# A Mamba and MoE block on one core: z's projection moved to the convolution's bank, state copies moved to ScalarE, routing hits moved to VectorE, a new prologue order

**Trace summary.** The page is one execution under the profiler, slowest core; times in us unless marked ns, Lnnn a source line. Parts: engine busy times, 40 slices in busy tenths (PEclk is TensorE's granted clock), DMA queues, the critical chain, the costliest instruction groups (busy, mean ns, idle before and its releaser), DMA issues.

```text
span 2343.9 us, 59357 instructions
## 1 busy us (share of the span) xinstructions
PE 2207.3 (94%) x16272; PEld 2029.2 (87%) x16272; DVE 2185.2 (93%) x2921; ACT 1641.6 (70%) x3169; POOL 2009.6 (86%) x1624
## 2 busy tenths in 40 slices
PE   6878999999999999999999999999999999999887
PEld 6768898889889988988988998898898889889776
DVE  7969999999999999999989999999999999999996
ACT  6567777777777777777767777777777777777553
POOL 0268899999999998999888999899989989999985
PEclk8889999999999999999999999999999999999999
DMA  7531222223222322323222232223223232211311
GB/s 225 191 105 51 73 71 66 55 53 104 52 67 70 86 51 51 91 52 80 70 66 55 52 105 55 67 70 84 49 52 91 55 80 71 63 42 36 91 41 20
DMA packets 115319, 170.48 MB, mean 73 GB/s; under 512 B 26994, under 2 KB 102770, under 8 KB 106804
## 3 DMA queue, kind: packets, MB, share of 16 engines
q1 hardware_dynamic: 87412, 138.07, 17.7%
q0 software_dynamic: 27648, 29.38, 9.0%
HBM read 137.63 MB, written 33.96 MB: 73 GB/s over the span
## 4 chain that ended last, share of the span: by engine, by line
PE 47%; DVE 17%; issue 15%; POOL 10%; ACT 4%; DVEq 1%; ACTq 1%; POOLq 0%; DMA 0%
PE ps_m L1349 12%; PE ps_hT L1439 11%; DVE hy L1815 10%; PE ps_m L1362 8%; POOL bm L740 6%; PE ps_x L1242 6%; DVE hy L1828 4%; PE ps_q L1319 4%; PE ps_q L1278 2%; PE ps_x L1252 2%; DVE tg L1737 1%; POOL out L716 1%; ACT ps_a L1062 1%; PE ps_q L1311 1%; ACT th L886 1%
## 5 line engine op out<-in xcount | busy, mean ns | idle before, releaser
L1828 DVE SCALAR_TENSOR_TENSOR hy<-ps_hT,c_t,hy 128x512 f32<-128x512 f32 x1024 | 749.4, 732 | 44.5 <-PE ps_hT L1439 43.4
L740 POOL TENSOR_TENSOR bm<-duT,big 128x1024 f32<-128x1024 f32 x256 | 665.2, 2600 | 12.9 <-DVE hy L1815 8.4
L740 POOL TENSOR_TENSOR bm<-big 128x1024 f32<-128x1024 f32 x256 | 662.5, 2588 | 6.7 <-DVE hy L1815 3.3
L1439 PE MATMUL ps_hT<-cst,hy 128*128 128x128 f32 x4096 | 627.8, 276 | 38.4 <-DVE hy L1815 35.6
L1349 PE MATMUL ps_m<-xbT,wmoe 128*128 128x160 f32 x4096 | 624.1, 300 | 10.4 <-ACT gs L935 5.7
L1815 DVE TENSOR_TENSOR_SCAN hy<-ps_a,state,bm 128x512 f32<-128x512 f32 x480 | 613.6, 1278 | 3.1 <-ACT ps_a L1062 1.3
L1815 DVE TENSOR_TENSOR_SCAN hy<-ps_a,bm 128x512 f32<-128x512 f32 x480 | 584.6, 1218 | 18.5 <-ACT ps_a L1062 11.6
L1349 PEld LDWEIGHTS ps_m<-xbT,wmoe 128*128 128x128 f32 x4096 | 573.2, 190 | 17.3 <-issue 12.8
L1439 PEld LDWEIGHTS ps_hT<-cst,hy 128*128 128x128 f32 x4096 | 477.3, 141 | 114.6 <-issue 79.2
L1062 ACT ACTIVATE ps_a<-big,negA 128x512 f32<-128x512 f32 x480 | 327.7, 691 | 96.3 <-DVE hy L1815 94.0
L1062 ACT ACTIVATE ps_a<-dT,negA 128x512 f32<-128x512 f32 x480 | 327.3, 691 | 59.9 <-DVE hy L1815 55.5
(11 more groups left out here) (193 smaller groups left out, 2982.8 us busy)
## 6 DMA issues: line engine op xcount, KB each, us to landing
big<-bT_d SPq DMA_DIRECT2D x64, 1024.0 KB, 4.9
wmoe<-in_w12T SPq DMA_DIRECT2D x64, 256.0 KB, 3.5
wmoe<-in_w3T SPq DMA_DIRECT2D x64, 128.0 KB, 3.4
xnP<-xnT_d SPq DMA_DIRECT2D x64, 128.0 KB, 4.5
xnE<-xnT_d SPq DMA_DIRECT2D x60, 128.0 KB, 2.1
out<-ygT POOLq DMA_DIRECT2D x60, 128.0 KB, 3.2
taps<-taps_d SPq DMA_DIRECT2D x8, 768.0 KB, 4.5
big<-in_x SPq DMA_DIRECT2D x8, 512.0 KB, 6.0
```

What stands on the lines that cost most here:

```text
L740: eng.tensor_tensor(bm[j % 2][:], duT[it.uu % 2][:, 2 * half:2 * half + 2, :], bbc[:, bass.ds(it.q % 2, 1), n, :].broadcast_to([P, 2, H]), ...
L1439: ins = eng.transpose(ps_hT[tt % 2][:, e * P:(e + 1) * P], h[n % 2][:, e, tt * P:(tt + 1) * P], ident)
L1828: eng.scalar_tensor_tensor(out=y[par][:, tt, :], in0=ps_hT[tt % 2][:, :], scalar=c_t[par][:, tt, bass.ds(it.q * NPI + n, 1)], in1=y[par][: ...
```

**Timings so far.**

| what | value |
|---|---|
| median of 3 runs | 2351.19 us (2346.94 to 2352.62) |
| the profiled execution's own time | 2345.65 us |
| its span in the trace | 2343.9 us |
| busy share: PE, DVE, POOL, ACT | 94%, 93%, 86%, 70% |
| scans on DVE (L1815), mean of one | 1218 and 1278 ns |
| additions of states on DVE (L1828), mean of one | 732 ns |
| state copies on POOL (L698) | 256 copies, mean of one 420 ns |

**Reference program.**

```python
# x: (4, 1024, 256); E = 512 channels, N = 16 states; once forward, once on the flipped sequence
xi, z = split(xn @ in_w)                       # projection
xi = silu(conv4(xi) + conv_b)                  # causal convolution of 4 taps
dt, Bm, Cm = split(xi @ xproj_w)
delta = softplus(dt @ dt_w + dt_b)
h = exp(delta * A) * h + (delta * xi) * Bm     # scan over time, 512 x 16 states
y = einsum(h, Cm) + xi * Dp
out += (y * silu(z)) @ out_w
# experts: slot = expert * C + position; buf.at[slot].set(xf[token]); silu(g) * u; out.at[token].add(weight * yb)
```

**Change tried.** Five things are done. The projection of z goes to bank `ps_x` in place of `ps_q`; it waits for `c_done`, and the next tile's `xi_in` waits until z has been read. No exponential goes to `ps_x` any more. The copies of the scan's last column (`save`) and of the convolution's halo go from GpSimd to ScalarE. The products of hits and weights go from GpSimd to VectorE. The prologue's order is new on all engines, with the second unit's first tile (`next_xi`, `next_conv`) now ahead of the loop; step numbers in the loop are new.

```diff
-PE_AT = dict(zlast=3, xi=-6, conv=(-1, 0), proj=3, v=6, c=5, y=17, z=8, turn=13, out=(15, 15), slots=1,
-             gate=(7, 9, 12, 14), up=(7, 11, 14, 15), down=(18, 18, 20, 20), rows=22)
-ACT_AT = dict(zlast=4, xi=-5, conv=(-3, 0), tanh=1, proj=5, c=6, abs=7, softplus=7, log=8, y=20, z=9, turn=13,
-              out=16, slots=5, gate=(9, 10, 13, 15), half=(9, 10, 13, 15), down=22, rows=23, third=9, logset=3)
-DVE_AT = dict(zlast=5, u2=2, delta=7, z=9, up=(8, 12, 14, 16))
-POOL_AT = dict(halo=3, du=(5, 7), gated=6, hidden=(5, 7, 8, 9), gather=-6, accum=9, scatter=12)
+PE_AT = dict(zlast=6, xi=-6, conv=(-1, 0), proj=2, v=6, c=4, y=17, z=9, turn=13, out=(14, 14), slots=1,
+             gate=(7, 10, 11, 12), up=(7, 11, 13, 14), down=(18, 19, 20, 20), rows=22)
+ACT_AT = dict(halo=2, save=(5, 10, 14, 19), zlast=7, xi=-3, conv=(-3, -3), tanh=2, proj=5, c=6, abs=7,
+              softplus=8, log=8, y=19, z=9, turn=13, out=16, slots=3, gate=(9, 11, 12, 14),
+              half=(9, 11, 12, 15), down=22, rows=23, logset=3)
+DVE_AT = dict(zlast=7, u2=1, delta=9, z=9, up=(9, 11, 13, 15))
+POOL_AT = dict(halo=7, du=(6, 7), gated=5, hidden=(5, 7, 8, 9), gather=-6, accum=8, scatter=12)
...
-        def ex_of(s):
-
-            return ps_x if s == ACT_AT["third"] else ps_a[s % 2]
...
@@ GpSimd: weights, move_halo and save taken out
-            def weights(half, k):
...
-                    eng.tensor_tensor(to_add[n % 2][:, :, SR:2 * SR], hit[n % 2],
...
-            def save(it, n):
-
-                held(scan_done, it.g * 16 + (4 * n + 4 + SCAN0))
-                col = H - 1 if DIR[it.uu] == 0 else 0
-                eng.tensor_copy(state[:, bass.ds(it.q * NPI + n, 1), :],
-                                h[n % 2][:, :, col:col + 1].rearrange("p e a -> p a e")).then_inc(saved, 1)
...
@@ ScalarE
-                eng.activation(sz[:], ps_q[:, :], ACT.Tanh, scale=0.5).then_inc(tz_done, 1)
+                eng.activation(sz[:], ps_x[:, :], ACT.Tanh, scale=0.5).then_inc(tz_done, 1)
...
+            def next_xi():
+                xi_out(DIR[1], TT)
+
+            def next_conv(i):
+                conv_now(DIR[1], TT, i)
...
+            def save(it, n):
+
+                held(scan_done, it.g * 16 + (4 * n + 4 + SCAN0))
+                col = H - 1 if DIR[it.uu] == 0 else 0
+                eng.activation(state[:, bass.ds(it.q * NPI + n, 1), :].rearrange("p a e -> p (a e)"),
+                               h[n % 2][:, :, col:col + 1].rearrange("p e a -> p (e a)"), ACT.Copy).then_inc(saved, 1)
+
+            def move_halo(d, ps):
+
+                held(tap, ps + 1)
+                tail, head = xi[:, :, P:P + HALO], xi[:, :, 0:HALO]
+                src, dst = (tail, head) if d == 0 else (head, tail)
+                eng.activation(dst, src, ACT.Copy).then_inc(halo, 1)
...
@@ TensorE
+            def next_xi():
+
+                xi_in(DIR[1], TT, None, TT - 1)
+
+            def xi_in(d, ps, gated=None, used=None):
                 eng.wait_ge(xnp_in, (ps - TT) * 16 + 16)
-                eng.wait_ge(c_done, ps)
-                if scanned is not None:
-                    eng.wait_ge(scan_done, scanned)
+                eng.wait_ge(c_done, ps if used is None else used)
+                if gated is not None:
+                    eng.wait_ge(sz_done, gated)
...
             def z_in(d, es, pro):
                 eng.wait_ge(xne_in, es * 16 + 16)
-                if pro:
-                    eng.wait_ge(d_done, es + (2 * TT + 1))
-                else:
-                    eng.wait_ge(last_sz, es - (ITERS - 2 * TT - 1))
-                eng.wait_ge(o_sb, es)
+                eng.wait_ge(c_done, es + (2 * TT + 1) if pro else ITERS)
+                eng.wait_ge(sz_done, es)
                 for k in range(KD):
-                    ins = eng.matmul(ps_q[:, :], xnE[:, k, :], in_w[d][:, k, E:2 * E],
+                    ins = eng.matmul(ps_x[:, :], xnE[:, k, :], in_w[d][:, k, E:2 * E],
...
-            def yg_turn(es):
+            def yg_turn(es, pro):
                 eng.wait_ge(sz_done, es + 1)
+                eng.wait_ge(o_sb, es)
+                if pro:
+                    eng.wait_ge(d_done, es + (2 * TT + 1))
+                else:
+                    eng.wait_ge(last_sz, es - (ITERS - 2 * TT - 1))
                 eng.wait_ge(yg_done, es + 1)
...
@@ VectorE, hits
                     eng.wait_ge(s_hit, n + 1)
-                    eng.tensor_tensor(to_add[n % 2][:, :, 0:SR], hit[n % 2], per_token(token1[:, t0:t0 + TG], SR),
-                                      ALU.mult).then_inc(s_token, 1)
+                    eng.tensor_tensor(to_add[n % 2][:, :, 0:SR], hit[n % 2], per_token(token1[:, t0:t0 + TG], SR), ALU.mult)
+                    eng.tensor_tensor(to_add[n % 2][:, :, SR:2 * SR], hit[n % 2], per_token(wt[:, k, t0:t0 + TG], SR),
+                                      ALU.mult).then_inc(s_addend, 1)
...
@@ VectorE, silu_z
-                eng.scalar_tensor_tensor(out=sz[:], in0=sz[:], scalar=1.0, in1=ps_q[:, :], op0=ALU.add,
+                eng.scalar_tensor_tensor(out=sz[:], in0=sz[:], scalar=1.0, in1=ps_x[:, :], op0=ALU.add,
...
```

More of the change, by code:

```diff
@@ L254, in mixed_block @@
             sem("s_fold"), sem("s_crow"), sem("s_places"), sem("s_cum"), sem("s_dif"), sem("s_exp"), sem("s_slot"))
-        s_in_row, s_hit, s_token, s_weight, s_added = (sem("s_in_row"), sem("s_hit"), sem("s_token"), sem("s_weight"),
-                                                       sem("s_added"))
+        s_in_row, s_hit, s_addend, s_added = sem("s_in_row"), sem("s_hit"), sem("s_addend"), sem("s_added")
         s_table, s_tabst = sem("s_table"), sem("s_tabst")
@@ L336, in due, with begun @@
             return (before, now, after)[1 - step // STEPS] if step % STEPS == s else None
+        def begun(it):
+            return isinstance(it.g, int) and it.g == 0
         def first_g(b, uu):
@@ L514, in _ @@
             load_x(3)
+            load_w(0)
             load_router()
-            load_w(0)
+            load_expert(0)
             load_x(4)
+            load_x(5)
             store_turned(0)
-            load_x(5)
+            load_expert(1)
+            load_x(6)
+            load_expert(2)
+            load_x(7)
             store_turned(1)
-            load_x(6)
-            load_x(7)
+            store_b(0, 0, 0)
+            load_expert(3)
             store_turned(2)
[L524 to L539, removed]
             load_expert(4)
             load_expert(5)
-            store_rows(4)
-            load_base(1)
+            store_turned(3)
+            store_rows(0)
+            load_base(0)
+            store_rows(1)
+            store_turned(4)
+            store_zero(xf_d)
+            store_turned(5)
+            store_zero(out)
+            store_rows(2)
+            load_base(1)
+            load_w(1)
+            store_rows(3)
+            store_rows(4)
+            first_pro()
+            store_b(0, 1, 1)
+            store_taps(0, taps)
+            store_turned(6)
+            load_expert(6)
+            store_rows(5)
+            load_expert(7)
+            store_turned(7)
             store_taps(1, taps1)
[L545 to L548, removed]
             store_b(0, 2, 2)
-            store_turned(7)
-            store_rows(5)
-            load_expert(6)
+            store_rows(6)
+            store_rows(7)
             store_table()
-            store_rows(6)
-            load_expert(7)
-            store_rows(7)
             store_b(0, 3, 3)
@@ L627, in zero_halo @@
                 eng.memset(xi[:, :, 0:HALO] if d == 0 else xi[:, :, P:P + HALO], 0.0).then_inc(halo0, 1)
[L629 to L634, removed]
             def make_du(uu, q, ps, i):
@@ L675, in _ @@
             eng.wait_ge(s_const, 16)
-            def weights(half, k):
[L678 to L682, removed]
-                    eng.tensor_tensor(to_add[n % 2][:, :, SR:2 * SR], hit[n % 2],
-                                      wt[:, k, t0:t0 + TG].rearrange("p (t a) -> p t a", a=1).broadcast_to([P, TG, SR]),
-                                      ALU.mult).then_inc(s_weight, 1)
             make_taps(0, taps)
-            weights(0, 0)
-            weights(0, 1)
             make_taps(1, taps1)
-            weights(1, 0)
-            weights(1, 1)
-            def save(it, n):
-                held(scan_done, it.g * 16 + (4 * n + 4 + SCAN0))
-                col = H - 1 if DIR[it.uu] == 0 else 0
-                eng.tensor_copy(state[:, bass.ds(it.q * NPI + n, 1), :],
-                                h[n % 2][:, :, col:col + 1].rearrange("p e a -> p a e")).then_inc(saved, 1)
             def gather_rows(g):
@@ L749, in iteration @@
                         product(now, j)
[L750 to L753, removed]
                     near = [2 * j, before, now, after]
@@ L769, in iteration @@
                     if it and it.pro:
-                        d = DIR[(it.uu + 1) % UNITS]
-                        move_halo(d, it.g + TT)
```

(150 more changed lines are left out.)

**Outcome.** The edit saved 2.4% of the run time.

The changed kernel takes 2294.32 us (median of 4 runs, 2290.79 to 2297.79) against 2349.35 us before (the three runs above and a fourth); the medians differ by 55 us. The ratio is 0.9755, with a 95% interval of 0.9739 to 0.9771, so the kernel is some 2.4% faster.

What follows compares the result with a forecast made beforehand. VectorE was taken to set the loop's pace, with only its idle time to win. The sum was 2351 - 18 (delta) - 8 (prologue) = 2325 us, with copies almost nothing and hits zero; range 2296 to 2353 us.

Steps and rivals of the forecast that it cites:

- VectorE sets the pace: In the loop, VectorE is busy 572.58 us of 600, so at most 27.4 us of each 600, about 4.6%, can be won.
- The later delta: In the loop, delta moves from step 7 to 9, removing much of 12.7 us log wait per 600; counted 18 us.
- The additions of states: In the loop, they wait 12.1 us in 600 for TensorE; named among VectorE's idle time, with no gain counted.
- VectorE hardly waits for GpSimd: In the loop, that wait is 0.6 us in 600, so taking state copies from GpSimd alone is worth almost nothing.
- The prologue gives back 8 us: First scans wait 10.8 us for exponentials; doing the next tile's xi ahead of the loop returns about 8 us.
- Strongest way to the other side: In the loop, late exponentials cost VectorE 0.7 us per iteration, giving 2370 us; slower by over 0.3% had chance 0.15.

**Why the prediction was right in direction and too small.**

The main cause: VectorE, whose work stays the same (2185.2 us before, 2184.5 us after), stands still 47 us less, because two waits that came back in every iteration are gone. One is delta's wait for softplus's logarithm, 45.2 us over the loop: delta now comes two steps later, at a place where VectorE would otherwise wait for TensorE. With delta and softplus's exponential alone put back at their old steps, the changed kernel took 2347.6 us, 53 us more than 2294.3 us. The other is the wait of an iteration's first addition of states for TensorE, 10.8 us of 600 before and none after: the output projection and an expert's matmul come a step earlier, so that a turn of states stands ahead of the convolution. Besides, GpSimd had to be relieved: with the small copies alone put back on it the changed kernel took 2320.5 us, 26 us more. The two runs together lose more than the whole gain of 55 us, so these are not terms that add up. For the copies it was shown that they are worth their time only where the rest is in place: moved alone in the kernel before, they gained nothing (2351.5 us against 2352.2).

Point by point:

- **"VectorE sets the pace and only its idle time can be won."** Its idle time did bound the gain, but that VectorE alone sets the pace isn't shown. The span lost 47.8 us, VectorE's idle time 47.1 and TensorE's 49.7, with the work of both unchanged. In the changed kernel 33.7 us of VectorE's waits in the loop are for TensorE, which in turn starts the next tile's xi when VectorE has read z. So each of the two waits for the other.
- **"The later delta no longer waits for the logarithm; of 46 us at stake, 18 count, since some comes back."** The mechanism is right. Over the loop 45.2 us of delta's waits went, and 22.8 us came back at the products with up and of z, which leaves 22.4 us. That 18 came so near is in part luck, as nothing was given for how much would come back. Nor is 22.4 us the price of delta's step: with the old step 53 us were lost, of which only 7.5 us in 600 were delta's own wait. The product with up waited 15.0 us in 600 in place of 4.2, as delta's 0.7 us no longer lay in the time that TensorE needs from z to up.
- **The additions of states, which waited 12.1 us in 600 for TensorE, got no term.** This is the step that failed. The prediction named this wait as one of the two that make up most of VectorE's idle time, put it at nothing in its sum, and gave no reason. Over the loop it fell from 43.1 to 17.4 us, by 25.7 us; in 600 us, the first addition of an iteration lost its 10.8 us, and the others rose from 1.2 to 3.8. With delta's 22.4 us that makes 48.1 us, close to the 49.3 us by which the loop from first to last scan shortened; of the 29 us by which the forecast gain of 26 us fell short, this term is the largest part. The new steps of the output projection and the expert's matmuls removed it: with the old ones (and their readers' on ScalarE and VectorE) alone put back, 7.3 us in 600 returned at just this addition, while with delta or the copies put back none did.
- **"VectorE hardly waits for GpSimd, so the copies are worth almost nothing by themselves."** True of the kernel before: with only the copies moved it took 2351.5 us against 2352.2. What it missed is that the other gains need this one: in the changed kernel the copies on GpSimd make the scans wait for its products 11.3 us in 600 in place of 0.9. A wait of 0.6 us in the old profile did not show how near GpSimd was, at 547.6 us busy of 600, to being waited for once other waits had gone.
- **"The prologue gives back 8 us."** Wrong. The wait for exponentials, 10.8 us, fell to 0.4 us, but the first scan started at 136.05 us after 136.26. It now waits 4.8 us for GpSimd's product, which waits for the load of B, and the last tile's delta starts 1.8 us later than before. Over the profiled runs, first scans started at 135.5 to 136.8 us with the old prologue (3 kernels) and at 132.8 to 136.6 us with the new one (5 kernels), so the prologue, with the routing hits' move in it, is worth about 1 us and its scatter is larger than that. The first iteration of the loop, 33.0 us before and 31.9 us after, gained another 1 us.
- **"Strongest way to the other side: exponentials late with two banks and five more copies."** It did not come: from 600 to 1200 us the waits of the changed kernel name no scan that waited for an exponential. The four copies of an iteration take ScalarE 4 x 0.19 us, not the 0.42 us each that GpSimd's rows gave as a bound. For a copy of 4 elements within SBUF, the Trainium skill's "VectorE: DVE Perf Modes", section on the TRN2 errata, has 224 cycles plus the elements at 1.2 GHz, which gives an estimate of 190 ns; the trace agrees, with 194 ns.

What z's new bank does could be shown by what the old one costs. In the kernel before, TensorE stood ahead of z's matmuls in 56 iterations, 0.4 to 0.8 us each, until VectorE had read delta from the bank that they shared, 29.5 us in all; in the changed kernel it does not stop there. With z back in the old bank, its steps moved on by one or two and all else as changed, the kernel took 2551 us: TensorE stood 2.2 us an iteration until delta had been read from that bank, ScalarE up to 5.4 us for z, and the next scans up to 3.6 us for their exponentials. That a late item holds up everything behind it agrees with the Trainium skill's "PSUM — Partial Sum Buffer", section "Engine vs sequencer instructions", by which ScalarE, VectorE and GpSimd take their queues strictly in order, and matmuls start in program order. Of the 4.0 us that an iteration lost, some 1.8 us are z's matmuls at a lower clock (see the last section). The kernel before with a later delta and z in the old bank took 2427.6 us, though delta's wait was gone. So with the steps that were tried the late delta could not be had without the new bank; whether other steps would have done it was not tried.

What the new steps of the expert's matmuls are worth in time stays open. The changed kernel with the old ones took 2438 us, because the old steps of the gate fell on ScalarE's new block of xi and convolution and made exponentials late (24.4 us in 600); that is a collision of old with new, and no measure of the steps alone.

**What to carry to other kernels.**

Count the idle time of the busiest engines by what ended it, give each of these waits a term with a reason, a zero too, and look for what would wait next. An engine that is busy over 90% of the time and is hardly waited for today may be waited for as soon as other waits go, as GpSimd was here, so relief that measures nothing alone can be worth 1% in company. Where two engines wait for each other, work put into the time in which one waits anyway costs little, as delta's 0.7 us did here. A buffer shared by two stages fixes their order in every engine's list, and giving one stage another bank may be worth most for the steps that it sets free; here that was not measured by itself. In lists that run in order, moving delta back by two steps, and the exponential ahead of it by one, cost 2.3% here, so steps are changed and measured as a set.

**What was not expected of the hardware.**

With z in the old bank of the changed kernel TensorE's clock fell once an iteration. Before z it had stood still for 0.56 and then 2.15 us, with four short transposes between; then z's four matmuls took 3.65 us, against 1.88 us in the changed kernel. The view by windows gives the granted clock (third from the end) of that stretch as 0.55, near the lower of the two levels, 1.2 GHz of 2.4, and as 1.00 ahead of it and behind it. So after these stops TensorE lost some 1.8 us more. Shorter stops left no such mark: in the kernel before, z's matmuls took 1.96 us after a stop of 0.65 us, and in the kernel before with the later delta, a single stop of 1.84 us was followed by a granted clock of 1.00 in the next 3.4 us.

```profile
1030.00:1040.80 10.80, 8.18 (x62) 7.17 (x60) 10.56 (x14) 8.38 (x16) 10.25 (x7) 1.00 0.30 61
1040.80:1044.60 3.80, 3.71 (x6) 1.69 (x7) 1.77 (x2) 0.00 (x0) 3.64 (x3) 0.55 0.00 0
1044.60:1056.00 11.40, 11.40 (x88) 11.20 (x87) 8.42 (x11) 8.53 (x20) 6.49 (x5) 1.00 0.16 45
```
